# A decoder block in fp32 on one core: first operands loaded early, scores ahead of end turns, value products in the score banks

**Trace summary.** One profiled execution on the slowest core, in us unless ns is written; L12 is line 12 of the kernel. 1 busy time (PEld: TensorE's weight loads), 2 busy tenths in 40 slices (PEclk: granted clock), 3 DMA queues, 4 the chain that ended last, 5 costly groups with the idle time before them and its releaser, 6 DMA issues.

```text
span 2777.9 us, 46482 instructions
## 1 busy us (share of the span) xinstructions
PE 2567.4 (92%) x14504; PEld 2035.0 (73%) x14504; DVE 1334.2 (48%) x4703; ACT 1232.0 (44%) x3555; POOL 664.6 (24%) x1142
## 2 busy tenths in 40 slices
PE   8999999999999999997679999999999999999986
PEld 4788878888878888885456777777777677776765
DVE  1433344333433343333346655666566665666654
ACT  1321232212322222221566666666766666766641
POOL 2110001100110011101123333334433343333432
PEclk9999999999999999998789999999999999999998
DMA  3210012000210021003011111111111111101100
GB/s 139 99 46 31 23 53 70 31 23 31 73 42 31 23 70 41 32 27 113 24 44 45 49 47 40 46 55 51 44 49 40 52 55 48 51 31 55 40 24 31
DMA packets 59861, 133.44 MB, mean 48 GB/s; under 512 B 7586, under 2 KB 10787, under 8 KB 59684
## 3 DMA queue, kind: packets, MB, share of 16 engines
q1 hardware_dynamic: 43172, 77.01, 9.0%
q0 software_dynamic: 16512, 54.38, 5.6%
HBM read 93.78 MB, written 37.59 MB: 47 GB/s over the span
## 4 chain that ended last, share of the span: by engine, by line
PE 29%; DVE 10%; ACT 8%; issue 5%; POOL 1%; DMA 0%; DVEq 0%; SPq 0%; ACTq 0%; POOLq 0%
PE p_mmp L56 6%; PE p_mmp L58 6%; PE p_mmp L57 6%; ACT post_probs L1199 5%; PE p_trp L1052 3%; DVE post_probs L1279 2%; PE p_trp L1098 2%; PE p_scores L1085 2%; PE p_mmp L1122 2%; PE p_mmp L1120 2%; ACT post_hT_hi L1169 1%; DVE post_x1T_lo L1260 1%; DVE post_x L1301 1%; DVE post_hT_lo L1260 1%; ACT post_pT L1185 1%
## 5 line engine op out<-in xcount | busy, mean ns | idle before, releaser
L1199 ACT ACTIVATE post_probs<-post_probs,post_shift 128x154 f32<-128x154 f32 x1024 | 418.6, 412 | 113.0 <-DVE post_shift L1282 104.9
L538 ACT ACTIVATE attn_pT_hi<-a_trp 128x512 fp32r<-128x512 f32 (+3 forms) x160 | 85.0, 532 | 549.0 <-PE a_trp L465 549.0
L1279 DVE CUSTOM_DVE_ANT_0 post_probs<-p_scores,post_mask_row 128x154 f32<-128x154 f32 x1024 | 253.6, 313 | 57.1 <-PE p_scores L1085 52.4
L56 PE MATMUL scores<-attn_xT_hi,attn_qT_lo 128*128 128x512 f32 (+3 forms) x640 | 230.2, 360 | 7.5 <-issue 5.0
L58 PE MATMUL scores<-attn_xT_hi,attn_qT_hi 128*128 128x512 f32 (+3 forms) x640 | 230.5, 360 | 0.0
L57 PE MATMUL scores<-attn_xT_lo,attn_qT_hi 128*128 128x512 f32 (+3 forms) x640 | 230.1, 360 | 0.0
L56 PE MATMUL a_mmp<-attn_v_hi,attn_pT_lo 128*128 128x512 f32 x544 | 222.6, 409 | 1.8 <-DVE attn_pT_lo L605 1.8
L58 PE MATMUL a_mmp<-attn_v_hi,attn_pT_hi 128*128 128x512 f32 x544 | 213.3, 392 | 0.0
L57 PE MATMUL a_mmp<-attn_v_lo,attn_pT_hi 128*128 128x512 f32 x544 | 212.2, 390 | 0.0
L613 DVE CUSTOM_DVE_ANT_0 attn_probs<-scores,attn_alibi 128x512 f32<-128x512 f32 (+3 forms) x160 | 97.9, 612 | 225.0 <-PE scores L58 222.1
L1199 ACT ACTIVATION_READ_ACCUMULATOR post_probs<-post_probs,post_shift 128x1 f32 x1024 | 192.5, 188 | 0.0
(11 more groups left out here) (229 smaller groups left out, 6415.8 us busy)
## 6 DMA issues: line engine op xcount, KB each, us to landing
attn_x_in<-xT_tiles_in SPq DMA_DIRECT2D x64, 256.0 KB, 2.7
attn_res<-x_rows_in POOLq DMA_DIRECT2D x64, 256.0 KB, 2.9
x<-attn_res POOLq DMA_DIRECT2D x64, 256.0 KB, 2.4
post_x<-x SPq DMA_DIRECT2D x16, 1024.0 KB, 5.2
post_x_res<-x SPq DMA_DIRECT2D x64, 256.0 KB, 2.6
result<-post_y POOLq DMA_DIRECT2D x64, 256.0 KB, 2.4
post_kT<-ctx_kT SPq DMA_DIRECT2D x16, 308.0 KB, 3.5
post_vm<-ctx_vm SPq DMA_DIRECT2D x16, 256.0 KB, 2.9
```

Source lines behind the costliest of these rows:

```text
L56: pe.matmul(out, ll, rh, start=start, stop=False, skip_group_check=skip)
L538: act.activation(pT[m % 2][0][:, 0:w], trp[bank_of("tr", kind, key)][:, 0:w], ACT.Copy) \
L1199: act.activation(head, head, ACT.Exp, bias=shift[:, at % 2, j:j + 1], scale=float(DH) ** -0.5, accum_out=row_sum[:, at % 2, j:j + 1]).then ...
L1279: dve.tensor_tensor_reduce(probs[n % 2][:, j, :], scores[:, j % 4, at:at + CTX], mask_row[:], 1.0, CUT, ALU.add, ALU.max, row_max[:, j:j + ...
```

**Starting point.**

| | us |
|---|---|
| median of 3 runs | 2782.22 |
| lowest, highest | 2781.67, 2793.65 |
| the profiled execution | 2779.43 |
| its span in the trace | 2777.9 |
| PE busy | 2567.4 (92%) |
| DVE busy | 1334.2 (48%) |
| ACT busy | 1232.0 (44%) |
| POOL busy | 664.6 (24%) |

**Computes.**

```python
x = _layernorm(x + attn(x))          # causal, one head of 512, ALiBi bias
x = _layernorm(x + xattn(ctx, x))    # 16 heads of 32, 154 masked keys
x = _layernorm(x + ffn(x))

# ffn, for each row:
V = x @ Wv.T + bv
s = _ln(V @ Wg.T + bg) * g_r + b_r + sigmoid(alpha) * (_ln(norms) * g_c + b_c)
w = softmax over the 2 largest of the 8 entries of s
out = V + sum over the 2 chosen experts e of w[e] * (silu(V @ W1[e].T + b1[e]) @ W2[e].T + b2[e])
```

**Patch.**

1. **First operands.** A class `FirstGroup` holds the tensors of x1's rows, the keys, the first part of the values (`vm`), the mask and the small tables, now in the space that part one's transposed x leaves. SP loads them for group 0 in part one: x1's rows behind wq, once the first tiles are stored, and keys, `vm` and tables around wo and wv. POOL no longer waits for x1's stores at the end of part one; SP waits for them in part two, ahead of the first load that needs them all. w2 is loaded in part two. The waits for POOL's constants and for the tables, and the three small operations on alpha, gains and shifts, move from the start of part two into QAW and QAM.
2. **Fill.** QAW and QAM get an order of their own, `FILL`, in which `scores.(n+2)` stands ahead of `pT.n.2`. DVE waits, ahead of the row maxima, for POOL's `probs_end` of the row whose buffer it overwrites. In `norm` POOL fills `probs_end` ahead of the spread inverses, in all kinds.
3. **Drain.** In AMF's last row `inv.3 pv.3 om.3` stand ahead of `tanh`, and `moments silu` behind `oT.3`. MF and F get new orders; in both, `yv` and `yw` go into the score banks, one for each tile, with a semaphore of their own (`y_full`).

```diff
+class FirstGroup:
+    def __init__(self, nc, scope, x1_d, kT_d, vm_d, mask_d, bg_d, alpha_d, gain_d, shift_d):
...
+        self.x1_stored = [sem(f"a_stored{i}") for i in range(2)]
...
-            for weight in ready:
-                weight.load(sp)
+            ready[0].load(sp)
+            for k in range(2):
+                sp.wait_ge(stored[k], 16 * (4 // 2) + 16)
+            first_in.load_rows(sp, 0)
+            sp.wait_ge(c_stored, 96)
+            first_in.load_keys(sp, 0)
+            ready[1].load(sp)
+            first_in.load_value_rows(sp, 0)
+            first_in.load_small(sp)
+            ready[2].load(sp)
...
             pool.wait_ge(c_stored, 96)
-            for k in range(2):
-                pool.wait_ge(stored[k], 16 * B * NT // 2 + 16)
...
+            yv.0 yv.1 wo.0 ranks gate_exp wo.1 wa.0 yv.2 weigh wo.2 wa.1 x2.0 wo.3 wa.2 x2.1 yv.3 wa.3 x2.2 hT.0 x2T.0 x2.3 yw.0 x2T.1 gate.0
+            hT.1 ye.0 ga.0 ys.0 x2T.2 gate.1 yw.1 y.0 ga.1 ye.1 x2T.3 hT.2 gate.2 ys.1 ga.2 hT.3 gate.3 ga.3 yw.2 ye.2 yw.3 y.1 moments
+            tanh silu ys.2 ye.3 y.2 ys.3 y.3
         """,
         "F": """
-            ranks gate_exp yv.0 weigh hT.0 hT.1 yw.0 ye.0 yv.1 yw.1 ye.1 ys.0 hT.2 y.0 yv.2 yw.2 ye.2 ys.1 hT.3 y.1
-            yv.3 yw.3 ye.3 ys.2 y.2 ys.3 y.3
+            yv.0 yv.1 ranks gate_exp yv.2 weigh yv.3 hT.0 hT.1 yw.0 ye.0 yw.1 ye.1 ys.0 hT.2 hT.3 yw.2 y.0 ye.2 ys.1 yw.3 y.1
+            ys.2 ye.3 y.2 ys.3 y.3
         """,
     }
+    LAST["AMF"] = SCHEDULE[:SCHEDULE.rindex("pT.7.0")] + "pT.7.0 pT.7.1 gate.3 ga.3 pT.7.2 inv.3 pv.3 om.3 tanh oT.3 moments silu"
+    APART = ("MF", "F")
+    FILL = """
+        pT.0.0 pT.0.1 scores.2 xq.3 norm.1 qe.3 ranks pT.0.2 x1T.0 wo.0 gate_exp exps.2.0 wa.0 wo.1 exps.2.1 wa.1 split.0
+        pT.1.0 pT.1.1 scores.3 wo.2 norm.2 weigh x1T.1 pT.1.2 x2.0 x1T.2 wa.2 wo.3 x2.1 exps.3.0 inv.0 pv.0 wa.3 exps.3.1 om.0 oT.0
...
+        pT.7.0 pT.7.1 scores.1 gate.3 norm.0 ga.3 pT.7.2 tanh xq.2 moments exps.1.0 silu qe.2 inv.3 pv.3 exps.1.1 om.3 oT.3
+    """
...
-        steps = [step for step in LAST.get(kind, SCHEDULE).split()
+        steps = [step for step in LAST.get(kind, FILL if kind in ("QAW", "QAM") else SCHEDULE).split()
...
                     if what == "norm":
+                        pool.wait_ge(exp_done, g * (EXPS * NH) + EXPS * (t + 1))
+                        pool.tensor_tensor(probs_end[k][:, :, 0:CREM], probs[k][:, :, P:CTX],
+                                           ones[:].unsqueeze(2).broadcast_to([P, HALF, CREM]),
+                                           ALU.mult).then_inc(probs_ready, 1)
                         pool.wait_ge(inv_ready, g * NH + t + 1)
...
-                        pool.tensor_tensor(probs_end[k][:, :, 0:CREM], probs[k][:, :, P:CTX],
...
                     elif what == "yv":
-                        out = mm_bank(what, at)
+                        if kind in APART:
+                            pe.wait_ge(s_out, G * NH)
+                            pe.wait_ge(y_in, max((f - 1) * T, (G - 3) * T) + at + 1)
+                            out = scores[:, at, :]
+                        else:
+                            out = mm_bank(what, at)
...
                     dve.wait_ge(s_full, g * NH + n + 1)
+                    if n > 1 or kind != "Q":
+                        dve.wait_ge(probs_ready, g * NH + n - 1)
```

More of the change, by code:

```diff
@@ L268, in attention_part @@
         res_full = [sem(f"a_res_full{i}") for i in range(2)]
-        stored = [sem(f"a_stored{i}") for i in range(2)]
+        stored = first_in.x1_stored
         tr_full = sem("a_tr_full")
@@ L703, in post_part @@
     PLANS = {kind: plan(kind) for kind in KINDS}
-    uses = {ring: {kind: [s for s in plan if s[0] in names] for kind, plan in PLANS.items()}
+    uses = {ring: {kind: [s for s in plan if s[0] in names and not (s[0] == "yv" and kind in APART)]
+                   for kind, plan in PLANS.items()}
             for ring, names in (("tr", TRANSPOSES), ("mm", PRODUCTS), ("hi", SPLIT))}
@@ L768, in post_part @@
         y = [sb(f"y{i}", [P, D]) for i in range(2)]
-        bg = sb("bg", [P, GW])
-        alpha = sb("alpha", [P, 1])
-        gains = sb("gains", [P, 2, E])
-        shifts = sb("shifts", [P, 2, E])
         before = sb("before", [P, E, E])
@@ L1175, in mm_ready @@
                     return k, mmp[k]
+                if kind == "QAM":
+                    act.wait_ge(small_in, 64)
+                    act.activation(alpha[:], alpha[:], ACT.Tanh, scale=0.5).then_inc(alpha_tanh, 1)
                 for what, *numbers in PLANS[kind]:
@@ L1219, in body @@
                         act.sem_inc(q_out, 1)
+                    elif what == "ye" and kind in APART:
+                        act.wait_ge(y_full, (f - (G - 2)) * T + at + 1)
+                        act.wait_ge(stored[at % 2], 16 * (f * (T // 2) + at // 2) + 16)
+                        act.activation(y[at % 2][:], scores[:, at, :], ACT.Copy).then_inc(y_in, 1)
                     elif what == "ye":
@@ L1243, in _ @@
         def _(dve):
[L1244 to L1253 removed]
+            def body(kind, q, a, m, f, i):
+                if kind == "QAM":
+                    dve.wait_ge(alpha_tanh, 1)
+                    dve.wait_ge(constants, 12)
+                    dve.tensor_scalar(alpha[:], alpha[:], 1.0, 0.5, ALU.add, ALU.mult).then_inc(tables, 1)
+                    dve.wait_ge(tables, 1)
+                    for t in (gains, shifts):
+                        dve.tensor_scalar(t[:, 1, :], t[:, 1, :], alpha[:, 0:1], None, ALU.mult).then_inc(tables, 1)
+                    dve.wait_ge(tables, 3)
                 chain_m = Chain(dve, chain_m_sem, T + 7)
```

136 lines of the change are left out of this document (75 added, 61 removed).

**Effect.** The edit saved 1.4% of the run time.

Run beside it, the kernel before has a median of 2784.76 us in four runs and the changed kernel one of 2745.98 (2738.29 to 2752.20). The ratio is 0.9855, with a 95% interval from 0.9825 to 0.9885: faster by 1.45%, 38.8 us. That is inside the range (2717 to 2754) and 15 above the forecast of 2731. The changed kernel's profiled execution took 2748.4, its span is 2746.9.

What follows compares the result with a forecast made beforehand. PE was taken to fill the loop; in QAW PE and ACT wait for each other, and PE idles at the boundary and drain. Gains 8.2 + 14 + 8.5 + 20.5 = 51.2 took 2782.2 to 2731 us, range 2717 to 2754.

Steps and rivals of the forecast that it cites:

- Term 1: Boundary between part one and part two: PE's and ACT's first work comes earlier, 8.2 us gained, bounds 5.6 to 9.8.
- term 2: QAW: scores ahead of the end turn give ACT's waits cover, 14 us gained, bounds 11 to 17.
- Term 3: QAM: PE's waits before the end turns shrink, 8.5 us gained, bounds 5 to 10.
- (a): Rival in QAW: the low granted clock eats the gain, 4.2 us go in place of 14, total 2741; chance 0.08.
- Term 4: Drain, MF and F: value products fill PE's gap and ranks start earlier, 20.5 us gained, bounds 16.3 to 24.2.
- Term 5: Part two's loop: POOL's reorder and DVE's new wait have cover, 0 us, bounds -1.5 to 1.5.
- The third: Drain sign: forecast wrong if F's ranks do not start some 17 us earlier against the last attention product's end.
- (b): Rival in QAW and QAM: exponentials start when they did, fill gains 0, 28.7 us left, total 2753.5; chance 0.08.
- (c): Rival in the loop: POOL's reorder has no cover and costs 62 us, total 2793, slower; chance 0.02.

Runs made afterwards that it cites:

- e5: Only the change's first part (early loads, no POOL wait for stores), old orders, part one's tensors in their old place: 2774.71 us, ratio 0.9969 to the kernel before.
- e2: The changed kernel with the unused space 64 bytes shorter, so part one's tensors lie where they were before the change: 2732.12 us, ratio 0.9815 to the kernel before.
- e6: The kernel before with only the change's second part, the fill orders and POOL's order in norm: 2763.93 us, ratio 0.9930.
- e7: The kernel before with only the change's third part, the new orders of AMF's last row, MF and F: 2760.32 us, ratio 0.9918.
- e4: The changed kernel run once more, unaltered, beside the other experiments: 2742.39 us.
- e1: The kernel before with part one's tensors 64 bytes further on and nothing else changed: 2794.42 us against 2783.02, ratio 1.0042.

**Why the prediction was right, and where it was not.**

- **Term 1, the boundary** (8.2, range 5.6 to 9.8): 7.9 in the trace and in e5. One step in it was off: I took POOL's drain as it was, 2.03; it became 3.10, so the transposes came 6.7 earlier and not 7.6. What hangs on ACT was larger than the 0.6 that I counted: from the first transpose to the first q product 7.13 became 5.93, 1.2. (The upper bound adds up to 9.7, not 9.8.)
- **Terms 2 and 3, the fill** (14 and 8.5; bounds 11 to 17 and 5 to 10): the stages are 11.3 and 6.8 shorter in the changed kernel's profile, 15.9 and 5.9 in e2's, and e6's total is 18.7 lower. The path that I named is there, but it carries a little over half of the sum of 22.5: PE's idle time fell by 12.3. Counted as term 2 counted, the thirteen waits of 19.2 us became nine of 8.6, not 5: 10.6 in place of 14. Term 3 missed by more: of 8.5 us of PE's idle time in QAM 2.8 went (3.0 in e2, 3.1 in e6), since end turns still wait, in part now for POOL. What made up for it is PE's busy time at a higher granted clock, 5.7 us in the changed kernel's profile and 9.4 in e2's. The prediction had the clock of these stages as a danger only, in rival (a), and at nothing in the sum. That the two terms came out near their size is in this part luck.
- **Term 4, the drain** (20.5, bounds 16.3 to 24.2): 22.1 in the profile, 22.3 in e7, by the steps named: the hidden transpose at 55.4 after the last attention product against 56.2 forecast, the tail at 23.2 against 23.1. The pair of POOL and DVE met as forecast, at another instruction: L1383, a scaling of 8 numbers in each partition with one SBUF input, took 1.29 beside POOL's subtraction of 1.30 (at 2709.28, with POOL idle, it took 0.17), where I had named operations of two inputs. The price was 1.1, not 0.8. The Trainium skill, SBUF — State Buffer, section Who interferes with whom, names such scalings (`tensor_scalar`) among the operations that can take the shared ports, when their operands meet certain conditions. This row agrees.
- **Term 5, the loop: 0, and part one, not named at all.** This is the step that failed. The prediction costed what the moved loads issue and wait for, and took for granted that a matmul of unchanged shape and order keeps its duration. The tensors' places were in the diff (`rest` and `first_in.size`), and I priced them at nothing without a word. In part one they cost 10.3 in the total (e4 against e2), 8 of them in the 1200 causal score matmuls. In the loop, 5.1 longer in the first profile and 1.7 in e4, PE's busy time is 2.7 longer in the first, with wo and wv at the slower pitch, and its idle time 2.4. The second is the fill's price from e6: the prediction said that the low halves of x1T would be as late as the scores and no later, and that POOL's order had cover.
- **The prediction's own signs.** It called itself wrong if the loop moved by more than 2, or if ACT in QAW still waited for DVE's shifts. Both happened (5.1 in the first profile; five waits, 6.2 us). The third did not: the ranks start 48.7 after the last attention product, where they started 66.6 after it, 17.9 earlier.
- **The rivals.** (a) did not happen: QAW at a granted clock of 0.81 is (1 - 0.81) x 91.84 = 17.4 us short of full clock, where it was 22.4 short between the same marks before. (b) fell with e6. (c) is there only in small: some 3 us in the loop, not 62.
- The forecast of 2731 is met by e2, for which nothing but part one's placement was undone. Its sum holds there with two things that the prediction did not have, the clock's 9.4 us for it and the loop's 5.0 against it. The range held the changed kernel's time by its width for terms that I knew of, not by foresight of these.

**What to carry over.**

When a change moves tensors, compare their start addresses before and after, even for the code that it leaves alone, and compare the pitch of matmuls of the same shape. A sum of sizes is not the space taken where starts are rounded up. If a stage that was not touched changes its length, settle that with a kernel that moves nothing but the addresses (e1) before any story on clocks. And where a stage runs at a low granted clock, split what it gained into PE's idle time and PE's busy time for the same matmuls: here a third of the fill's gain was clock, and by the length alone it passed for waits.
